# The first batch's score stacks built on TensorE, and a new order of maxima and fillers

**Profile.** How to read it: one execution, slowest core, us unless ns; L and a number is a source line. 1 busy time by engine, 2 the same in 40 slices (tenths; PEclk the granted TensorE clock), 3 DMA queues, 4 the chain that set the end, 5 groups by cost and what they waited for, 6 DMA issues and landing times.

```text
span 1087.0 us, 19812 instructions
## 1 busy us (share of the span) xinstructions
PE 1035.9 (95%) x7252; PEld 578.1 (53%) x7252; DVE 908.5 (84%) x1831; ACT 710.1 (65%) x1031; POOL 496.2 (46%) x733
## 2 busy tenths in 40 slices
PE   7998999999999999999999999999999999999997
PEld 6754445454555545454555545455554545455467
DVE  3787779899898989889898989989898988989267
ACT  2046667676677767676777766777676767676652
POOL 5513101846157451865237451765239261523325
PEclk8999999999999999999999999999999999999999
DMA  5401400041001400032001500023000410000000
GB/s 202 53 2 39 67 2 12 21 73 24 21 6 37 75 2 22 21 56 41 3 20 31 79 8 23 22 36 60 1 22 2 78 18 22 2 2 21 2 21 21
DMA packets 22385, 34.54 MB, mean 32 GB/s; under 512 B 3600, under 2 KB 12944, under 8 KB 21904
## 3 DMA queue, kind: packets, MB, share of 16 engines
q1 hardware_dynamic: 21904, 32.75, 15.2%
q10 hardware_dynamic: 384, 0.52, 0.2%
HBM read 12.29 MB, written 4.19 MB: 15 GB/s over the span
## 4 chain that ended last, share of the span: by engine, by line
PE 73%; ACT 19%; issue 4%; DVE 1%; POOL 1%; DMA 1%; SPq 0%; ACTq 0%; POOLq 0%; DVEq 0%
PE ps_s L611 21%; ACT prob L883 17%; PE ps_o L627 10%; PE ma L731 9%; PE ma L719 6%; PE ma L720 5%; PE ma L721 4%; PE mb L673 3%; PE ma L705 3%; PE ma L583 2%; PE ps_m L597 2%; PE mb L688 1%; PE mb L694 1%; PE mb L650 1%; PE mb L643 1%
## 5 line engine op out<-in xcount | busy, mean ns | idle before, releaser
L1044 DVE TENSOR_REDUCE row_max<-ps_m 128x1 f32<-128x512 f32 x1024 | 661.3, 683 | 111.3 <-PE ps_m L597 109.0
L883 ACT ACTIVATE prob<-ps_s 128x1024 f32<-128x1024 f32 x512 | 525.0, 1025 | 272.4 <-PE ps_s L611 261.3
L611 PE MATMUL ps_s<-q_stack,k_stack 26*128 26x512 f32 x1024 | 265.7, 494 | 34.5 <-ACT prob L883 24.8
L627 PE MATMUL ps_o<-prob,v_aug 128*32 128x512 f32 x2048 | 272.8, 605 | 0.0
L611 PEld LDWEIGHTS ps_s<-q_stack,k_stack 26*128 26x128 f32 x1024 | 104.4, 181 | 314.6 <-ACT prob L883 249.6
L597 PE MATMUL ps_m<-k_stack,q_stack 24*128 24x512 f32 x1024 | 257.0, 494 | 0.3
L719 PE MATMUL ma<-feat_rest,wgu_sb 128*128 128x256 f32 x472 | 144.8, 307 | 0.0
L720 PE MATMUL ma<-feat_high,wgu_sb 128*128 128x256 f32 x472 | 132.4, 281 | 0.0
L721 PE MATMUL ma<-feat_high,wgu_sb 128*128 128x256 f32 x472 | 132.1, 280 | 0.0
L731 PE MATMUL ma<-wd_sb,hid 128*128 128x256 f32 x448 | 115.4, 395 | 0.0
L719 PEld LDWEIGHTS ma<-feat_rest,wgu_sb 128*128 128x128 f32 x472 | 88.6, 188 | 29.1 <-DVE hid L1088 16.4
(11 more groups left out here) (184 smaller groups left out, 1217.8 us busy)
## 6 DMA issues: line engine op xcount, KB each, us to landing
q_stack<-feat_hi SPq DMA_DIRECT2D x124, 64.0 KB
xT_sb<-in_xT SPq DMA_DIRECT2D x8, 512.0 KB, 3.6
xr<-in_x SPq DMA_DIRECT2D x16, 256.0 KB, 2.9
q_stack<-feat_lo SPq DMA_DIRECT2D x62, 64.0 KB
out<-xr SPq DMA_DIRECT2D x15, 256.0 KB, 2.2
k_stack<-feat_hi SPq DMA_DIRECT2D x64, 32.0 KB
prob<-in_wg SPq DMA_DIRECT2D x1, 1024.0 KB, 6.2
prob<-in_wu SPq DMA_DIRECT2D x1, 1024.0 KB, 8.2
```

The lines of the kernel that those rows point to most:

```text
L611: mm = nc.tensor.matmul(ps_s[:, n % 2, :], k_stack[b.parity][rows, g // GROUPS, kt * P:(kt + 1) * P], q_stack[b.parity][rows, place:place ...
L627: mm = nc.tensor.matmul(ps_o[32 * at:32 * at + 32, :], v_aug[b.parity][:, kt, g, :], prob[:, (4 * quad + i) % 8, :], start=(quad % 8 == 0) ...
L883: nc.scalar.activation(prob[:, at:at + 2, :], ps_s[:, :, :], ACT.Exp, scale=SCALE).then_inc(exp_done, 1)
L1044: nc.vector.tensor_reduce(row_max[:, q % 2, qt % 2, g, place % 4:place % 4 + 1], ps_m[:, max_bank(b, n), :], AX.X, ALU.max).then_inc(maxed, 1)
```

**Old kernel.**

| what | value |
| --- | --- |
| median of 3 runs | 1087.14 us (1086.97 to 1088.02) |
| the profiled execution: its own time, its span | 1088.81 us, 1087.0 us |
| PE, DVE, ACT, POOL busy, share of the span | 95%, 84%, 65%, 46% |
| mean granted TensorE clock | 0.994 |
| first matmul of the maxima, first of the keys | 30.73 us, 63.71 us |
| waits of the keys' weight load for a DMA of maxima | 1.1 us, once |
| interval of two tiles of maxima in the preamble, as from 57.41 to 58.68 us | about 1.27 us |

**Reference program.**

```python
q = (x @ Wq.T).reshape(B, S, 32, 8).transpose(0, 2, 1, 3)
k = (x @ Wk.T).reshape(B, S, 8, 8).transpose(0, 2, 1, 3)
v = (x @ Wv.T).reshape(B, S, 8, 8).transpose(0, 2, 1, 3)
q = q * cos + _rotate_half(q) * sin
k = k * cos + _rotate_half(k) * sin
k, v = jnp.repeat(k, 4, axis=1), jnp.repeat(v, 4, axis=1)
attn = softmax(jnp.einsum('bhqd,bhkd->bhqk', q, k) * 8 ** -0.5, axis=-1)
out = jnp.einsum('bhqk,bhkd->bhqd', attn, v).transpose(0, 2, 1, 3).reshape(B, S, 256)
x = _layernorm(x + out @ Wo.T)
h = _silu(x @ w_gate) * (x @ w_up)
h = _sparsify_2to4(h)            # the two largest magnitudes of each four are kept
x = _layernorm(x + h @ w_down)
```

**Modification.** The first batch's stacks are no longer filled by DMA. GpSimd writes permutation matrices `perm` into a part of the weight tile that is not yet in use; TensorE multiplies `feat_hi` and `feat_lo` by them (`first_stack`, ten stacks, three before the maxima begin and seven between them), and ScalarE (VectorE for the first k) copies the result from PSUM into the stack. `feat_hi` of the first two chunks is cast straight from PSUM. GpSimd's second subtraction of the weights waits until all ten stacks are made, because it overwrites `perm`. The order of the tiles within a quarter of the maxima changes for all batches. The 56 fillers ahead of the maxima go, 16 others become 24, and the fillers between the maxima drop from 5 to 1 in halves with other work. The next batch's first two projections move from slots 21 and 22 to 25 and 26 of the preamble. In every step the third quarter's maxima are sent before k's stacks.

```diff
-FILL_START, FILL_QKV, FILL_WAIT, FILL_MAX, FILL_KEY = 20, 16, 56, 5, 6
+FILL_START, FILL_QKV, FILL_MAX, FILL_KEY = 20, 24, 5, 6
...
-    return 2 * (m // 16) + m % 2, 4 * heads + e % 4, 2 * half + e // 4
+    return 2 * (m // 16) + m % 2, 4 * heads + e // 2, 2 * half + e % 2
...
+PERM_Q, PERM_K = (0, 4), (8, 10)
+FIRST_STACKS = (("q", 0, None), ("k", 0, None), ("q", 1, None), ("q", 2, 0), ("q", 3, 2),
+                ("q", 4, 8), ("k", 1, 9), ("q", 5, 12), ("q", 6, 14), ("q", 7, 16))
...
         if step.first == -1 and stage == "Z":
-            at = (at[0] + 3, at[1])
+            at = (at[0] + 7, at[1])
+        if step.first == -1 and name == "pT2":
+            at = (SLOTS - LEAD, 1)
...
+        perm = wgu_sb[:, 1, 1].rearrange("p k f m -> p (k f) m")
+        def stack_bank(n):
+            return (ps_s[:, 0, :], ps_s[:, 1, :])[n % 2]
...
-                if bA.real:
-                    sp.wait_ge(stack_set, 2)
+                if bA.real and bA.first > 0:
+                    sp.wait_ge(stack_set, 1)
                     sp.wait_ge(pv_done, bA.plus(-2).count(32, 32))
-                    if bA.first == 0:
-                        send_k(sp, bA, 0)
-                        send_q(sp, bA, 0, 1)
-                        send_k(sp, bA, 1)
-                    else:
-                        for pair in range(2):
-                            send_q(sp, bA, 0, pair)
-                        for pair in range(2):
-                            send_k(sp, bA, pair)
+                    for pair in range(2):
+                        send_q(sp, bA, 0, pair)
                 if bB.real:
                     move_maxima(step, bB, 2)
+                if bA.real and bA.first > 0:
+                    for pair in range(2):
+                        send_k(sp, bA, pair)
...
+            def first_stack(n):
+                what, place, _ = FIRST_STACKS[n]
+                u = K0 if what == "k" else (Q0, Q1)[place // 4]
+                w = KV * HD + 1 if what == "k" else P
+                high, rest = (PERM_K[i] + place if what == "k" else PERM_Q[i] + place % 4 for i in range(2))
+                pe.wait_ge(perm_set, 1)
+                pe.wait_ge(split_made, u + 1)
+                if n == 3:
+                    pe.wait_ge(first_k_copied, 1)
+                elif n > 1:
+                    pe.wait_ge(stack_copied, 1 if n == 2 else n - 2)
+                nc.tensor.matmul(stack_bank(n), perm[0:w, high, :], feat_hi[0:w, u, :], start=True, stop=False)
+                w = min(w, KV * HD) if what == "k" else P
+                nc.tensor.matmul(stack_bank(n), perm[0:w, rest, :], feat_lo[0:w, u, :], start=False, stop=True).then_inc(perm_done, 1)
...
-                    if first and slot == SLOTS - LEAD:
-                        fill(FILL_WAIT)
                     for half in range(2):
                         burst(step, slot, half)
                         if first and slot >= SLOTS - LEAD:
-                            fill(FILL_MAX)
+                            for n, (_, _, behind) in enumerate(FIRST_STACKS):
+                                if behind == 2 * (slot - SLOTS + LEAD) + half:
+                                    first_stack(n)
+                            making = any(behind == 2 * (slot - SLOTS + LEAD) + half for _, _, behind in FIRST_STACKS)
+                            fill(1 if making or any(True for _ in mb_uses(step, slot, half)) else FILL_MAX)
...
+            def copy_stack(n):
+                what, place, _ = FIRST_STACKS[n]
+                act.wait_ge(perm_done, n + 1)
+                act.sem_inc(passed, 1)
+                nc.scalar.copy((k_stack if what == "k" else q_stack)[0][:, place, :], stack_bank(n)).then_inc(stack_copied, 1)
...
-                    for u in range(CHUNKS):
-                        split(dve, nc.vector, step.plus(1), u)
+                    for u in (Q0, K0):
+                        w = KV * HD if u == K0 else P
+                        dve.wait_ge(high_cast, u + 1)
+                        dve.sem_inc(passed, 1)
+                        nc.vector.tensor_tensor(feat_lo[0:w, u, :], features_bank(step.plus(1), u)[0:w, :], feat_hi[0:w, u, :].bitcast(F32),
+                                                ALU.subtract).then_inc(split_made, 1)
...
+                    dve.wait_ge(perm_done, 2)
+                    nc.vector.tensor_copy(k_stack[0][:, 0, :], stack_bank(1)).then_inc(first_k_copied, 1)
...
+                    split(pool, nc.gpsimd, bA, Q1)
                     pool.wait_ge(weights_in, 16 * 4)
-                    pool.wait_ge(split_made, CHUNKS)
                     for r in range(2):
                         nc.gpsimd.tensor_copy(wgu_sb[:, 0, r], gu_in(r)).then_inc(weights_high, 1)
                     for r in range(2):
+                        if r == 1:
+                            pool.wait_ge(perm_done, len(FIRST_STACKS))
                         pool.wait_ge(weights_high, r + 1)
                         nc.gpsimd.tensor_tensor(wgu_sb[:, 1, r], gu_in(r), wgu_sb[:, 0, r].bitcast(F32),
                                                 ALU.subtract).then_inc(weights_split, 1)
```

More of the change, by code:

```diff
@@ L321, in qkv_bank, with features_bank @@
             return (mb, ps_o, ps_s[:, 0, :], ps_s[:, 1, :])[tt] if b.r is None and b.first == 0 else mb
+        def features_bank(b, u):
+            return ps_o if b.first == 0 and u == K0 else mb
         early_in = sem("early_in")
@@ L350, in layer_kernel @@
         stack_in = [[sem(f"stack_in{half}{pair}") for pair in range(2)] for half in range(2)]
+        perm_zeroed = sem("perm_zeroed")
+        perm_set, perm_done = sem("perm_set"), sem("perm_done")
+        stack_copied = sem("stack_copied")
+        first_k_copied = sem("first_k_copied")
         scored = sem("scored")
@@ L451, in split @@
             eng.wait_ge(mb_read, mb_count(b.plus(-LAG["A"]), f"pT{u}"))
-            for pair in range(2):
-                eng.wait_ge(stack_in[u // Q1][pair], b.count(STACK_IN[u // Q1], 0))
+            if b.first == 1:
+                eng.wait_ge(perm_done, len(FIRST_STACKS))
+            if b.first > 1:
+                for pair in range(2):
+                    eng.wait_ge(stack_in[u // Q1][pair], b.plus(-1).count(STACK_IN[u // Q1], 0))
             eng.sem_inc(passed, 1)
@@ L591, in max_scores @@
                 g, place, qt = max_tile(n)
-                if n in (0, 16, 32, 48):
-                    pe.wait_ge(stack_in[n // 32][n // 16 % 2], b.count(STACK_IN[n // 32], STACK_IN[n // 32]))
+                if b.first == 0:
+                    if n == 0:
+                        pe.wait_ge(first_k_copied, 1)
+                    if n in (0, 4, 8, 12):
+                        pe.wait_ge(stack_copied, n // 4 + 1)
+                    if n in (32, 36, 40, 44):
+                        pe.wait_ge(stack_copied, (n - 32) // 4 + 6)
+                elif n in (0, 16, 32, 48):
+                    pe.wait_ge(stack_in[n // 32][n // 16 % 2], b.plus(-1).count(STACK_IN[n // 32], STACK_IN[n // 32]))
                 if n % 2 == 0:
@@ L635, in side_mb @@
                     pe.wait_ge(ma_read, ma_free(Unit(b, name == "ott3"), "ott"))
-                elif not (name.startswith("qkv") and b.r is None and b.first == 0):
+                elif not ((name.startswith("qkv") or name == "pT1") and b.first == 0):
                     pe.wait_ge(mb_read, mb_count(step, name) - 1)
@@ L687, in side_mb @@
                     for tt in range(TT):
-                        mm = nc.tensor.transpose(mb[0:w, tt * P:(tt + 1) * P], qk[:, tt, at:at + w], id_f[:])
+                        mm = nc.tensor.transpose(features_bank(b, u)[0:w, tt * P:(tt + 1) * P], qk[:, tt, at:at + w], id_f[:])
                 else:
@@ L785, in _ @@
                                 side_mb(step, name, b)
+                            if first and name == "pT1":
+                                for n in range(3):
+                                    first_stack(n)
                         if half == 1 and slot == 0 and bF.real:
@@ L908, in side @@
                     act.wait_ge(split_made, b.count(CHUNKS, u + 1 - CHUNKS))
-                    nc.scalar.copy(feat_T[0:w, u, :], mb[0:w, :]).then_inc(mb_read, 1)
+                    if b.first == 0 and u < Q1:
+                        nc.scalar.copy(feat_hi[0:w, u, :], features_bank(b, u)[0:w, :]).then_inc(high_cast, 1)
+                    else:
+                        nc.scalar.copy(feat_T[0:w, u, :], mb[0:w, :]).then_inc(mb_read, 1)
                 elif name.startswith("mt"):
@@ L989, in _ @@
                                 side(step, name, b)
-                                if first and name == "pT1":
-                                    act.wait_ge(stack_set, 2)
-                                    send_q(act, b, 0, 0)
+                            if first and name == "pT1":
+                                copy_stack(0)
+                                copy_stack(2)
+                        if first and slot >= SLOTS - LEAD:
```

(32 more changed lines are left out.)

**Forecast.** The prediction took a preamble chain of features, stacks, 24 pairs of maxima and first keys as the bound. Its terms, 9.5 + 1 - 1.5 - 3.9 - 1 + 0.5, saved 4.6 us, giving 1082.5 us, range 1077.5 to 1086.5.

**Effect.**

| | before | after |
| --- | --- | --- |
| median of 17 executions each | 1088.02 us | 1101.95 us |
| lowest, highest | 1086.90, 1113.69 us | 1087.76, 1106.23 us |
| profiled execution: time, span | 1088.81, 1087.0 us | 1104.33, 1102.5 us |
| mean granted clock in it | 0.994 | 0.970 |
| first maxima, first keys of batch 0 in it | 30.73, 63.71 us | 22.20, 77.10 us |

What follows compares the result with a forecast made beforehand.

Steps and rivals of the forecast that it cites:

- Maxima 9.5 us earlier, at 21.2 us: Preamble: stacks made by subtraction, permuting matmuls and copies replace the wait for DMAs; first maxima at about 21.2 us, not 30.73.
- The low clock at the start costs 1.5 us, because it ends by 26 to 28 us: Start of the maxima: pairs run at 1.2 GHz, some 1.9 us each, until the clock returns within 26 to 28 us; 1.5 lost.
- GpSimd's second subtraction of the weights waits for the tenth stack and stalls TensorE for 3.9 us: End of the preamble: the first quarter's maxima split stands behind that 4.6 us subtraction, so TensorE waits to transpose; about 3.9 us lost.
- The clock may fall again behind the stall, 1 us: After TensorE's wait for GpSimd: TensorE idles there, so the clock may drop again; counted as 1 us lost.
- Fewer fillers beside the projections give back 1 us: Preamble: fewer fillers beside the two projections of 1.21 us save about 1 us.
- Later steps keep what the preamble gains or loses: After the keys of batch 0: the saving should stay to the end, as only tile and DMA order change.
- The third quarter's maxima sent earlier, 0.5 us: Sending these maxima earlier saves at most the 1.1 us that the keys once waited for them; counted as 0.5 us.
- The way to a slower kernel: Later steps: k's later stacks or the new tile order hold up every step over 1 us, seven times; 1090 us; slower 0.05.

**Why the prediction was wrong.**

The prediction was 1082.5 us, faster; the measured ratio is 1.0081 and the median 1101.95 us.

The main cause is TensorE's clock. With the run of 56 fillers taken away, TensorE goes into the maxima at 1.2 GHz, and the maxima with their fillers do not lead out of it. In the profiled execution the granted clock was 0.50 from 22 to 52 us and again from 56 to 86 us, a pair of maxima took 2.08 us instead of 1.27, and this cost 18.2 us before the first keys and 2.2 us in them. That it hangs on the fillers was shown by the kernel before with those 56 removed and nothing else: 1111 to 1112 us in three of four executions, against 1088. And of 25 executions of the change and of variants of it without a run of fillers, 18 had a mean clock of 0.976 or less; of 34 executions of variants with 36 or 56 fillers put back, none was below 0.983. That nothing outside the clock and the stall costs as much was shown by the change with 36 fillers put back, the stall removed and five fillers in every half slot: a median of 1087.78 us over ten executions, at a clock of 0.997 to 1.000.

- *Maxima 9.5 us earlier, at 21.2 us.* Right in mechanism: 22.20 us in the profiled execution, 8.5 us earlier. Profiles of two variants with the same start have 20.34 and 20.40 us.
- *The low clock at the start costs 1.5 us, because it ends by 26 to 28 us.* This is the step that failed. The price of a pair, 1.9 us, was nearly right (2.08); the duration was not: the clock was low until 52 us and again from 56 to 86 us, and in place of 1.5 us this cost the 18.2 and 2.2 us above. The return by 28 us was read from a stretch of unbroken fillers and carried over to a stretch that has few of them. In the kernel before the low state lay inside the wait for the stacks' DMAs and cost nothing; the change removed both the wait and what ended the state.
- *GpSimd's second subtraction of the weights waits for the tenth stack and stalls TensorE for 3.9 us.* Right: 3.7 us. Removing the stall alone left three of four executions at 1099 to 1103 us.
- *The clock may fall again behind the stall, 1 us.* Right in kind, too small. In the profile of the change the clock had already fallen at 56 us, ahead of the stall; with only the 56 fillers put back it was 1.00 until the stall, then 0.50 from about 53 to 73 us, and the time was 1094 to 1099 us. The six pairs behind the stall at 0.8 us more are 4.9 us, the first keys some 1 more.
- *Fewer fillers beside the projections give back 1 us.* Right only where the clock holds: with the 56 fillers put back and the clock at 1.00, a half slot with a projection took 1.81 us with one filler, against 2.26 with five in the kernel before, so 0.9 for two. All the thinned half slots together, those with a stack among them, gave more: with 36 fillers back and no stall the lowest execution was 1082.42 us with them and 1085.79 us with five fillers everywhere. But the thinned half slots are a third way into the low clock: with 36 fillers back, no stall and these half slots thinned seven of ten executions had a clock of 0.983 to 0.989 and 1090 to 1094 us; with five everywhere all ten had 0.997 or more and 1086 to 1090 us.
- *Later steps keep what the preamble gains or loses.* Right: from the first residual to the end the two profiles differ by 0.1 us.
- *The third quarter's maxima sent earlier, 0.5 us.* Too small to be told apart. The wait of 1.1 us for a DMA of maxima does not show in the changed kernel, yet from the first residual to the end the two profiles differ by only 0.1 us. This part was not run alone, nor was the new order of the tiles.
- *The way to a slower kernel* was looked for in the later steps, in the order of tiles and of k's stacks. It lay in the preamble.

The Trainium skill's page "TensorE: Matmul & The Clock Gate", section "The HAM clock gate (the "warmup" mystery)", says that "the default state is throttled, and activity releases the throttle". The unbroken fillers agree: in the profile of before the clock was 0.50 until 26 us and 0.81 over 26 to 28 us, with the fillers running since 21.58. The 30.00 busy us of 30.00 at 0.50 do not agree, if activity is read as the profile's busy time. The same page of the Trainium skill, section "A second HAM failure mode: psum-queue depth-cycling", tells of a bf16 kernel with 512 columns in which short idle times between groups of matmuls were frequent enough to send the clock back and forth between its two levels. The fall at 46 us in the change with 36 fillers put back and no stall agrees in part: it happened once, after one wait of 0.46 us, with PE busy for 5.54 of the 6.00 us from 40 to 46. With five fillers in every half slot PE was busy for 6.00 of 6.00 us in that stretch and the clock stayed at 1.00; whether the short wait or the missing fillers made the difference was not separated.

**What to carry to other kernels.**

Fillers in a wait can have a second job that outlives the wait: here the work behind them found TensorE at 2.4 GHz because of them. When a change removes a wait, ask what state TensorE is in when the useful work begins, and keep an unbroken run of fillers long enough to bring it back; here 36 of them, 4.5 us at the high clock and 6 us with a start in the low one, were enough in all ten executions of the variant with five fillers in every half slot behind them. A wait hidden in one engine's program order (here a weight subtraction ahead of a tiny cast) can cost its own length and then the clock behind it: 4.2 us and about 20 us at 1.2 GHz with the 56 fillers put back. And a kernel whose executions lie in two heaps has to be timed often: a single one of the changed kernel could have read 1087.76 or 1106.23 us.

**What the runs showed of the hardware that was not expected.**

- The granted clock can stay at 0.50 while TensorE is booked as busy all the time: 30.00 of 30.00 us in the changed kernel from 22 us on, and 56.00 of 56.00 us from 32 to 88 us in the kernel before without its run of fillers. Pairs of maxima on 24 rows, each pair with five fillers of 128 rows, held the high clock where they found it (1.00 from 30 to 64 us in the kernel before) and did not bring it back where they did not.
- The same program takes either course. Of 17 executions of the change five had a clock of 0.985 or more and twelve of 0.976 or less; with five fillers in every half slot and nothing else altered, the profiled one of four kept the high clock from the start to the stall. One of 17 executions of the kernel before took 1113.69 us, close to the 1111 to 1112 us of that kernel without its run of fillers; the clock of this execution is not on record.
- In the profile after, six matmuls of a projection (50.86 us, for 1.98 us) and eight of the values (84.75 us, for 1.94 us) ran just ahead of the two returns of the clock, at about 52 and 86 us. The first projection, at 44.76 us for 2.12 us, brought no return, and in the change with only the 56 fillers put back the return at about 73 us had neither ahead of it, only keys, maxima and fillers. What ended the low states is open.
